# The three-part bf16 split of Q and K moved from VectorE to GpSimd in a pipelined Sinkhorn-attention encoder block

## The chip, the cores and the metric

One NeuronCore of one Trainium2 chip runs the whole program, on 64 images in one launch. The metric is the device time of that launch in microseconds (us), lower is better.

## What is computed

Each image becomes 274 tokens of width 192: 196 patch embeddings, one class token, and 77 text tokens. The block then adds an attention layer and a feed-forward layer. The attention takes a Sinkhorn plan (three rounds of row and column log-sum-exp) in place of a softmax. Cut to what matters:

```python
h = tokens(x, txt)                                  # [B, 274, 192]
hn = layernorm(h)
q, k, v = heads(hn @ Wq + bq), heads(hn @ Wk + bk), heads(hn @ Wv + bv)   # 12 heads of 16
scores = einsum('bhsd,bhtd->bhst', q, k) / 4
attn = sinkhorn(scores, rounds=3) * 274             # exp(scores + u + v)
h = h + layernorm(attn @ v @ Wo + bo + hn) * g + b
h = h + W1 @ gelu(W0 @ layernorm(h))                # with masks of mixed widths
```

Scores are needed at nearly fp32 precision. The kernel gets it from bf16 matmuls: q and k are each written as a sum of three bf16 numbers (`part[0]` is the value rounded to bf16, `part[1]` the rounded remainder, `part[2]` the rest), and the six products that matter are stacked along the contraction (`Q_BLOCKS`, `K_BLOCKS`), 96 rows deep.

## The kernel before

**Stages and passes.** Work is a software pipeline over images. A pass handles four of them at once: the stage "late" of image n-1 (feed-forward), "back" of n (second half of attention), "mid" of n+1 (scores, the first Sinkhorn rounds) and "front" of n+2 (embedding, layernorm, Q, K and V projections, and the split). There are 67 passes, 64 images and the ends; most are run by a hardware loop whose body holds two passes, so every second pass is followed by the jump back.

**Order.** Nothing is scheduled by a tool. Each engine runs its own list `one_pass(p)`, written out by hand, in order, and the engines meet at semaphores. TensorE puts results into four PSUM banks `work0` to `work3`, taken in turn by the jobs in `JOBS` ("Q_0" is the first half of Q, "K_1" the second half of K, "V_t" values, "G_c" the feed-forward's first matmul); `wait_full` waits for a job's bank, and the engine that reads it frees it with `work_free`. Score tiles go through four more banks.

**The end of a pass, around the change.** TensorE's list ends with the last third of the score tiles of round 2 (`score_tiles(p, 2, ...)`, 27 tiles), and in between them `h4(0)` to `h4(2)` (L532, 24 matmuls each, they wait for the weights `w_a`), the projections Q_0, Q_1, K_0, K_1 (L671) and V_0 to V_2. The next pass opens with the six G jobs (L633), two turns T4 (L545, L547), and then the first score tiles of the next image (L521), which wait until its stacks have landed. VectorE's list over the same stretch is `first_half_weights` (L1009 to L1015, writes `w_a`), `take_qk` (L1173, PSUM to the fp32 tile `qk_f` with bias and scale), `split_qk` (L1187 to L1191, four instructions for each of Q_0, Q_1, K_0, K_1) and `values` (L1201). SyncE waits for `parts_ready` of Q_0 and Q_1, issues six DMAs that copy the parts into `q_stack`, waits for K_0 and K_1, and issues six into `k_stack` (L400); all its DMAs, the image's load among them, go through that one queue. GpSimd does small work once a pass: three reciprocal square roots (L446), `h2b_sb` (L456), three copies (L472), and `hbo_next`, `hlb_next` (L479), which in its list are the last of a pass.

```python
                    for t, (stack, blocks) in enumerate(((q_stack, Q_BLOCKS), (k_stack, K_BLOCKS))):
                        sp.wait_ge(parts_ready, 4 * p.front + 2 * t + 2)
                        for i, part in enumerate(blocks):
                            sp.dma_start(stack[D * i:D * i + D, p.front_parity, :, :],
                                         qk_parts[:, t, part, :, :]).then_inc(stacked, 16)
```

Of the kernel before, what the change touches and what calls it, by code (L numbers as in the profile page):

```python
# [38 lines left out]
ALU = mybir.AluOpType  # L39
# [9 lines left out]
S = 274  # L49
# [42 lines left out]
LINKS = {"front": 2 + 4 * 3, "mid": 10 + 2 * GROUPS, "back": 14 - 2 * GROUPS}  # L92
# [80 lines left out]
def early_fusion_kernel(nc, x, txt, tok_w, tok_b, cls, wq, wk, wv, wo, bq, bk, bv, bo, ln_g, ln_b,  # L173
                        w_fc, b_fc, w_proj, b_proj, alpha_e, alpha_r, out):
    B = x.shape[0]
    with ExitStack() as ctx:
        def sb(name, shape, dt=F32):
            return ctx.enter_context(nc.sbuf_tensor(name, shape, dt))
# [42 lines left out]
        qk_r = sb("qk_r", [HALF, SP])  # L221
# [73 lines left out]
        parts_ready = sem("parts_ready")  # L295
        stacked = sem("stacked")
# [110 lines left out]
        def _(pool):  # L407
# [41 lines left out]
            def one_pass(p):  # L449
# [23 lines left out]
                if p.front is not None:  # L473
# [3 lines left out]
                    for dst, src, bias in ((hbo_next, hn_sb, bo_sb), (hlb_next, h_sb, ln_b_sb)):  # L477
                        for c, rows in WIDE:
                            nc.gpsimd.tensor_tensor(dst[0:rows, c, :], src[0:rows, c, :],  # L479
                                                    spread(bias, rows, c.stop - c.start),  # L480
                                                    ALU.add).then_inc(next_ready, 1)

# [382 lines left out]
        def _(dve):  # L865
# [302 lines left out]
            def take_qk(p, name, m, bias, scale):  # L1168

                if p.front is not None:  # L1170
                    job = f"{name}_{m}"
                    bank = wait_full(dve, p, job)
# [3 lines left out]

            def split_qk(p, name, m):

                if p.front is None:
                    return  # L1180
                i = 2 * (name == "K") + m
                wait_emptied(dve, p, f"{name}_{m}")
                if i == 0:

                    wait(dve, stacked, 16 * 2 * NBLK * p.front)
                part = [qk_parts[:, i // 2, n, m, 0:S] for n in range(PARTS)]
                step(p, "front", nc.vector.tensor_copy(part[0], qk_f[:, i, 0:S]))  # L1187
                step(p, "front", nc.vector.tensor_tensor(qk_r[:, 0:S], qk_f[:, i, 0:S], part[0],  # L1188
                                                         ALU.subtract))
                step(p, "front", nc.vector.tensor_copy(part[1], qk_r[:, 0:S]))  # L1190
                nc.vector.tensor_tensor(part[2], qk_r[:, 0:S], part[1], ALU.subtract)\  # L1191
                    .then_inc(parts_ready, 1)
# [14 lines left out]
            def one_pass(p):  # L1207
# [50 lines left out]
                split_qk(p, "Q", 0)  # L1258
# [3 lines left out]
                split_qk(p, "Q", 1)  # L1262
                take_qk(p, "K", 0, bk_sb, 1.0)
                split_qk(p, "K", 0)
# [3 lines left out]
                split_qk(p, "K", 1)  # L1268
# [63 lines left out]
```

## Time and profile before

| | us |
|---|---|
| runs of the kernel before | 5099.05, 5113.81, 5120.25 (median 5113.81) |
| span of the profiled execution, first to last instruction | 5096.3 |
| what lies around the span | 2.8 to the lowest run, 17.5 to the median |
| TensorE busy, matmuls | 4537.6 (89%) |
| VectorE busy | 3337.7 (65%) |
| ScalarE busy | 3132.6 (61%) |
| GpSimd busy | 600.8 (12%) |
| TensorE's clock granted, mean | 0.925 of full |

The profile is of one execution; times in it are counted from its first instruction. Busy shares are means over a span in which every engine has stretches of waiting and stretches without any. Matmuls overlap one another, so a row of several gives the time from the first start to the last end. The clock granted to TensorE has two levels, 1.2 and 2.4 GHz, shown as 0.5 and 1.0.

### The profile page before, as it was taken

The numbers are of one execution on the slowest core, as the hardware profiler recorded it, in microseconds if no ns is written. First come the engines' busy times: TensorE is split into PE (matmuls) and PEld (weight loads), VectorE is DVE, ScalarE is ACT, GpSimd is POOL, SyncE is SP. The second block draws the span as 40 slices with busy tenths as digits, with TensorE's granted clock in tenths as the row PEclk, the third lists the DMA queues.
The fourth block names the chain that finished last, engine by engine and source line by source line (L and its number), as shares of the span: only waits on it lengthen the run. The fifth ranks groups of instructions, "written<-read, shape, count | busy, mean of one in ns | idle before, by whom it ended". The sixth has DMA issues, their size and how long they took to land.

```text
span 5096.3 us, 128373 instructions
## 1 busy us (share of the span) xinstructions
PE 4537.6 (89%) x41344; PEld 2660.1 (52%) x41344; DVE 3337.7 (65%) x11759; ACT 3132.6 (61%) x12033; POOL 600.8 (12%) x863
## 2 busy tenths in 40 slices
PE   4898989988999889899899998998998989988998
PEld 2455555555555555555555555555555555555554
DVE  6666667666676666676666766766666667666664
ACT  3666666666666566666566666666665666666664
POOL 1011011010110110111101101101011011011110
PEclk7999999999999999999999999999999999999999
DMA  1110111111111101111111111011110111110110
GB/s 45 33 36 22 36 36 22 35 30 27 37 24 33 37 22 36 36 22 35 27 31 37 22 35 37 22 35 31 27 35 22 35 36 22 35 37 22 35 30 8
DMA packets 133086, 156.14 MB, mean 31 GB/s; under 512 B 21841, under 2 KB 123698, under 8 KB 132306
## 3 DMA queue, kind: packets, MB, share of 16 engines
q1 hardware_dynamic: 132306, 146.40, 13.7%
q8 instruction: 409, 6.70, 0.6%
q14 instruction: 371, 3.04, 0.3%
HBM read 45.28 MB, written 13.47 MB: 12 GB/s over the span
## 4 chain that ended last, share of the span: by engine, by line
PE 45%; DVE 26%; issue 13%; ACT 6%; POOL 4%; DMA 3%; SPq 2%; DVEq 0%; ACTq 0%; POOLq 0%
PE work L532 16%; PE score L521 8%; ACT G L788 6%; PE work L643 5%; PE work L633 5%; DMA k_stack<-qk_parts 3%; PE work L606 3%; PE work L671 3%; DVE neg_r L937 2%; SPq L400 2%; POOL h2b_sb L456 2%; DVE hn_sb L1133 2%; DVE neg_c L937 2%; DVE qk_r L1188 2%; PE work L545 2%
## 5 line engine op out<-in xcount | busy, mean ns | idle before, releaser
L788 ACT ACTIVATE PL<-score 128x274 f32<-128x274 f32 x1728 | 669.5, 404 | 806.5 <-PE score L521 737.4
L788 ACT ACTIVATE G<-score,neg_c 128x274 f32<-128x274 f32 x1728 | 823.7, 490 | 491.8 <-DVE neg_c L937 484.8
L788 ACT ACTIVATE junk<-score,neg_r 128x274 bf16<-128x274 f32 x1728 | 824.5, 489 | 92.9 <-DVE neg_r L937 87.4
L937 DVE TENSOR_REDUCE neg_c<-score 128x1 f32<-128x274 f32 x1728 | 657.0, 434 | 311.5 <-PE score L521 281.4
L937 DVE TENSOR_REDUCE neg_r<-score 128x1 f32<-128x274 f32 x1728 | 682.1, 438 | 259.8 <-PE score L521 257.1
L521 PE MATMUL score<-k_stack,q_stack 96*128 96x274 bf16 (+1 forms) x3072 | 717.3, 305 | 104.1 <-DMA k_stack<-qk_parts 66.4
L532 PE MATMUL work<-PL,w_a 128*32 128x274 f32 x9216 | 691.7, 438 | 18.0 <-DVE w_a L1015 13.7
L633 PE MATMUL work<-h2T,w_sb 96*128 96x274 f32 x1536 | 454.8, 462 | 105.4 <-issue 104.8
L446 POOL TENSOR_TENSOR rstd_b<-mv_b,minus_half 128x3 f32<-128x3 f32 x64 | 55.5, 867 | 4068.4 <-DVE mv_b L1083 4068.4
L521 PEld LDWEIGHTS score<-k_stack,q_stack 96*128 96x128 bf16 (+1 forms) x3072 | 254.6, 99 | 463.9 <-issue 225.8
L633 PEld LDWEIGHTS work<-h2T,w_sb 96*128 96x128 f32 x1536 | 340.7, 226 | 221.9 <-issue 135.2
L532 PEld LDWEIGHTS work<-PL,w_a 128*32 128x32 f32 x9216 | 297.9, 118 | 292.9 <-issue 95.9
L521 PE MATMUL score<-q_stack,k_stack 99*128 99x274 bf16 x1536 | 347.6, 288 | 102.9 <-ACT G L788 82.4
L643 PE MATMUL work<-w_sb,gT 128*128 128x192 f32 (+1 forms) x2304 | 401.7, 329 | 0.8 <-ACT gT L821 0.8
L1031 DVE RECIPROCAL recip<-work 128x12 f32<-128x12 f32 x192 | 43.5, 227 | 527.8 <-PE work L547 527.7
L788 ACT ACTIVATION_READ_ACCUMULATOR PL<-score 128x1 f32 x1728 | 362.0, 209 | 0.0
L788 ACT ACTIVATION_READ_ACCUMULATOR junk<-score,neg_r 128x1 f32 x1728 | 354.0, 205 | 0.0
L788 ACT ACTIVATION_READ_ACCUMULATOR G<-score,neg_c 128x1 f32 x1728 | 351.9, 204 | 0.0
L643 PEld LDWEIGHTS work<-w_sb,gT 128*128 128x128 f32 (+1 forms) x2304 | 318.6, 159 | 54.7 <-issue 1.4
L532 PE MATMUL work<-G,w_b 128*32 128x274 f32 x4608 | 330.9, 423 | 0.0
L521 PEld LDWEIGHTS score<-q_stack,k_stack 99*128 99x128 bf16 x1536 | 138.0, 97 | 330.0 <-ACT G L788 249.2
L532 PE MATMUL work<-G,v_w 128*32 128x274 f32 x4608 | 307.1, 399 | 0.0
(141 smaller groups left out, 6669.9 us busy)
## 6 DMA issues: line engine op xcount, KB each, us to landing
q_stack<-qk_parts SPq DMA_DIRECT2D x384, 108.0 KB, 3.5
k_stack<-qk_parts SPq DMA_DIRECT2D x384, 108.0 KB, 3.9
x_sb<-in_x SPq DMA_DIRECT2D x64, 588.0 KB, 4.7
out_tokens<-out_sb SPq DMA_DIRECT2D x64, 192.0 KB
h_sb<-in_txt SPq DMA_DIRECT2D x64, 44.2 KB
q_stack<-log_rows SPq DMA_DIRECT2D x64, 18.0 KB
k_stack<-log_rows SPq DMA_DIRECT2D x64, 18.0 KB
h_sb<-in_txt SPq DMA_DIRECT2D x64, 13.5 KB
```

What stands on the lines that cost most here:

```text
L400: sp.dma_start(stack[D * i:D * i + D, p.front_parity, :, :], qk_parts[:, t, part, :, :]).then_inc(stacked, 16)
L456: nc.gpsimd.tensor_tensor(h2b_sb[0:rows, c, :], h2_sb[0:rows, c, :], spread(b1_sb, rows, c.stop - c.start), ALU.add).then_inc(h2b_ready, 1)
L521: last = nc.tensor.matmul(score[r][:, 0:S], still[:, h, P * c:P * c + P], move[:, h, 0:S], start=True, stop=True)
L532: last = nc.tensor.matmul(bank[32 * j:32 * j + 32, 0:S], weights(i), matrix[:, k, :], start=(c == 0), stop=(c == 2))
L545: nc.tensor.transpose(bank[:, P * c:P * c + P], rows[:, g, P * c:P * c + P], ident[:])
L606: last = nc.tensor.matmul(bank[0:ROWS[t], 0:E], ctxT[:, g, P * t:P * t + ROWS[t]], wo_sb[:, g, :], start=(g == 0), stop=(g == GROUPS - 1))
L633: last = nc.tensor.matmul(bank[:, 0:S], w0_sb[:, half, P * c:P * c + P], h2T[:, half, :], start=(half == 0), stop=(half == 1))
L643: last = nc.tensor.matmul(bank[0:ROWS[t], 0:E], gT[:, c, P * t:P * t + ROWS[t]], w1_sb[:, c, :], start=(c == 0), stop=(c == HC - 1))
L671: last = nc.tensor.matmul(bank[0:HALF, 0:S], w[:, half, m, :], hnT[:, half, 0:S], start=(half == 0), stop=(half == 1))
L788: nc.scalar.activation(dst, score[slot % RING][:, 0:S], ACT.Exp, accum_out=total[:, col:col + 1], **bias).then_inc(score_free[slot % RING], 1)
L937: nc.vector.tensor_reduce((neg_r, neg_c)[which][:, col:col + 1], score[slot % RING][:, 0:S], op=ALU.max, axis=AX_X, negate=True).then_inc( ...
L1133: last = nc.vector.tensor_scalar(dst[0:rows, t, :], src[0:rows, t, :], mv[0:rows, t, 0:1], rstd[0:rows, t:t + 1], ALU.subtract, ALU.mult)
```

## The change

The four calls of `split_qk` leave VectorE's list and come to the end of GpSimd's, behind `hlb_next`, in the order Q_0, Q_1, K_0, K_1. The four arithmetic instructions of a split stay, with one difference: the remainder is written back into `qk_f`, in place, where VectorE wrote it to a tile of its own (`qk_r`, which is gone). Two small GpSimd instructions of one element (`pool_fence`) are added ahead of the two copies of each split. GpSimd's own steps wait for each other through a new semaphore `split_step`. VectorE's `take_qk` now waits until GpSimd has finished all splits of the image before, since it writes into `qk_f`.

```diff
-LINKS = {"front": 2 + 4 * 3, "mid": 10 + 2 * GROUPS, "back": 14 - 2 * GROUPS}
+LINKS = {"front": 2, "mid": 10 + 2 * GROUPS, "back": 14 - 2 * GROUPS}
...
+                    for name in "QK":
+                        for m in range(2):
+                            split_qk(p, name, m)
+
+            def split_qk(p, name, m):
+
+                i = 2 * (name == "K") + m
+                wait_emptied(pool, p, f"{name}_{m}")
+                if i == 0:
+                    wait(pool, stacked, 16 * 2 * NBLK * p.front)
+                f = qk_f[:, i, 0:S]
+                part = [qk_parts[:, i // 2, n, m, 0:S] for n in range(PARTS)]
+                before = 12 * p.front + 3 * i
+                nc.gpsimd.tensor_tensor(pool_fence[:], pad_one[:], pad_one[:], ALU.add)
+                nc.gpsimd.tensor_copy(part[0], f).then_inc(split_step, 1)
+                pool.wait_ge(split_step, before + 1)
+                nc.gpsimd.tensor_tensor(f, f, part[0], ALU.subtract).then_inc(split_step, 1)
+                pool.wait_ge(split_step, before + 2)
+                nc.gpsimd.tensor_tensor(pool_fence[:], pad_one[:], pad_one[:], ALU.add)
+                nc.gpsimd.tensor_copy(part[1], f).then_inc(split_step, 1)
+                pool.wait_ge(split_step, before + 3)
+                nc.gpsimd.tensor_tensor(part[2], f, part[1], ALU.subtract).then_inc(parts_ready, 1)
...
+                    wait(dve, parts_ready, 4 * p.front)
                     bank = wait_full(dve, p, job)
...
-                step(p, "front", nc.vector.tensor_copy(part[0], qk_f[:, i, 0:S]))
-                step(p, "front", nc.vector.tensor_tensor(qk_r[:, 0:S], qk_f[:, i, 0:S], part[0],
-                                                         ALU.subtract))
-                step(p, "front", nc.vector.tensor_copy(part[1], qk_r[:, 0:S]))
-                nc.vector.tensor_tensor(part[2], qk_r[:, 0:S], part[1], ALU.subtract)\
-                    .then_inc(parts_ready, 1)
```

What stands in the lists, first on VectorE, in the loop's body, from the first `take_qk` of a pass (row L1173 with `bq_sb`) through the second one to the weights `w_a`. Before:

```order
L1173 TENSOR_SCALAR qk_f<-work,bq_sb 96x274 [waits work_full3]
L323 REGISTER_ALU [waits work_free3]
L1187 CAST qk_parts<-qk_f 96x274 [waits stacked]
...
L1188 TENSOR_TENSOR qk_r<-qk_f,qk_parts 96x274 [waits vector_step_front]
...
L1190 CAST qk_parts<-qk_r 96x274 [waits vector_step_front]
...
L1191 TENSOR_TENSOR qk_parts<-qk_r,qk_parts 96x274 [waits vector_step_front]
...
L1173 TENSOR_SCALAR qk_f<-work,bq_sb 96x274 [waits work_full1]
...
L1009 RECIPROCAL w_a<-sigma 128x8 [waits score_free3]
```

And after the change, in the same place:

```order
L1196 TENSOR_SCALAR qk_f<-work,bq_sb 96x274 [waits work_full3,parts_ready]
L327 REGISTER_ALU [waits parts_ready]
L1196 TENSOR_SCALAR qk_f<-work,bq_sb 96x274 [waits work_full1]
...
L1031 RECIPROCAL w_a<-sigma 128x8 [waits score_free3]
L1034 TENSOR_SCALAR sigma_rest<-sigma,pad_one 128x1
```

The four rows of the split are gone from between the two takes; the same happens behind the other three takes, and the order of the rest is the same.

Then GpSimd, at the end of a pass in the loop's body. Before, the last instruction of a pass, `hlb_next`, is followed by the next pass's `rstd_b`:

```order
L479 TENSOR_TENSOR hbo_next<-hn_sb,bo_sb 18x192
L479 TENSOR_TENSOR hlb_next<-h_sb,ln_b_sb 128x384
L479 TENSOR_TENSOR hlb_next<-h_sb,ln_b_sb 18x192
L162 UNCONDITIONAL_BRANCH
L162 ISA
L446 TENSOR_TENSOR rstd_b<-mv_b,minus_half 128x3 [waits var_ready_b]
```

After the change, the first split (of Q_0) stands behind `hlb_next`, and the second begins behind it:

```order
L479 TENSOR_TENSOR hlb_next<-h_sb,ln_b_sb 18x192
...
L323 REGISTER_ALU [waits work_free3]
L495 TENSOR_TENSOR pool_fence<-pad_one 128x1 [waits stacked]
L496 CAST qk_parts<-qk_f 96x274
...
L498 TENSOR_TENSOR qk_f<-qk_f,qk_parts 96x274 [waits split_step]
...
L500 TENSOR_TENSOR pool_fence<-pad_one 128x1 [waits split_step]
L501 CAST qk_parts<-qk_f 96x274
...
L503 TENSOR_TENSOR qk_parts<-qk_f,qk_parts 96x274 [waits split_step]
...
L495 TENSOR_TENSOR pool_fence<-pad_one 128x1 [waits work_free1]
```

Six GpSimd instructions for each of the four splits, in one line one behind the other. The lists of TensorE, ScalarE and SyncE hold the same instructions in the same order as before.

## Rows read from the trace of the kernel before

**Rows 1.** The page: span, and the chain that ended last, by line.
```profile
span 5096.3 us, 128373 instructions
...
PE work L532 16%; PE score L521 8%; ACT G L788 6%; PE work L643 5%; PE work L633 5%; DMA k_stack<-qk_parts 3%; PE work L606 3%; PE work L671 3%; DVE neg_r L937 2%; SPq L400 2%; POOL h2b_sb L456 2%; DVE hn_sb L1133 2%; DVE neg_c L937 2%; DVE qk_r L1188 2%; PE work L545 2%
```

**Rows 2.** Waits of TensorE: us in total, times, longest us.
```profile
PE work L633 <- issue: 104.8, 29, 4.1
...
PE score L521 <- DMA k_stack<-qk_parts: 66.4, 35, 11.0
```

**Rows 3.** Timeline of VectorE, pass A: start, us, line, tiles.
```profile
2537.65 0.50 DVE L1173 TENSOR_SCALAR qk_f<-work,bq_sb 96x274 f32<-96x274 f32 x1 [4.98 <-PE work L671]
...
2540.83 0.23 DVE L1015 TENSOR_SCALAR w_a<-mask,sigma_rest 128x4 f32<-128x4 f32 x1
...
2545.48 0.49 DVE L1173 TENSOR_SCALAR qk_f<-work,bk_sb 96x274 f32<-96x274 f32 x1
...
2546.16 0.29 DVE L1187 CAST qk_parts<-qk_f 96x274 bf16<-96x274 f32 x1
...
2547.30 0.44 DVE L1191 TENSOR_TENSOR qk_parts<-qk_r,qk_parts 96x274 bf16<-96x274 f32 x1
```

**Rows 4.** Timeline of SyncE's queue, pass A, then pass B.
```profile
2542.91 3.83 SPq L400 DMA_DIRECT2D q_stack<-qk_parts  x6
2547.77 3.76 SPq L400 DMA_DIRECT2D k_stack<-qk_parts  x6
...
2622.93 5.40 SPq L400 DMA_DIRECT2D k_stack<-qk_parts  x6
```

**Rows 5.** Timeline of TensorE, pass A.
```profile
2541.30 1.59 PE L532 MATMUL work<-PL,w_a 128*32 128x274 f32 x24
...
2544.01 1.16 PE L671 MATMUL work<-hnT,wk_sb 96*96 96x274 f32 x4
...
2545.78 1.57 PE L532 MATMUL work<-PL,w_a 128*32 128x274 f32 x24
2547.29 5.82 PE L633 MATMUL work<-h2T,w_sb 96*128 96x274 f32 x24
...
2555.37 0.64 PE L521 MATMUL score<-k_stack,q_stack 96*128 96x274 bf16 x4 [1.33 <-DMA k_stack<-qk_parts]
```

**Rows 6.** Timeline of TensorE, pass B, across the loop's jump.
```profile
2626.02 9.03 PE L633 MATMUL work<-h2T,w_sb 96*128 96x274 f32 x24 [3.50 <-issue]
...
2635.92 0.64 PE L521 MATMUL score<-k_stack,q_stack 96*128 96x274 bf16 x4
```

**Rows 7.** Timeline of VectorE: the next layernorm output after pass A, after pass B.
```profile
2603.10 2.11 DVE L1133 TENSOR_SCALAR hn_sb<-h_sb,mv_f,rstd_f 128x192 f32<-128x192 f32 x3 [0.18 <-POOL rstd_f L446]
...
2683.75 2.04 DVE L1133 TENSOR_SCALAR hn_sb<-h_sb,mv_f,rstd_f 128x192 f32<-128x192 f32 x3
```

**Rows 8.** GpSimd's groups by form: count, busy us, mean ns.
```profile
L456 POOL TENSOR_TENSOR h2b_sb<-h_sb,b_sb 128x384 f32<-128x384 f32 x64 | 63.9, 998 | 210.6 <-DVE h_sb L1119 210.6
...
L472 POOL COPY hbo_cur<-hbo_next 128x576 f32<-128x576 f32 x64 | 42.3, 661 | 0.0
...
L456 POOL TENSOR_TENSOR h2b_sb<-h_sb,b_sb 18x192 f32<-18x192 f32 x64 | 37.3, 583 | 0.0
L470 POOL TENSOR_TENSOR pool_fence<-pad_one 128x1 f32<-128x1 f32 x64 | 12.3, 192 | 0.0
```

**Rows 9.** Line L1015, VectorE: ns min/median/max, first and last start.
```profile
L1015 DVE TENSOR_SCALAR w_a<-mask,sigma_rest x192: 229/229/1081, 114.8 to 5033.1; 128x4 f32<-128x4 f32 x192
```

**Rows 10.** Windows of 4.8 us after the first scores; behind POOL: PEclk, DMA share, GB/s.
```profile
368.40:373.20 4.80, 4.04 (x31) 1.65 (x31) 1.87 (x7) 2.41 (x9) 0.00 (x0) 0.64 0.26 99
...
2555.20:2560.00 4.80, 4.63 (x66) 2.42 (x70) 3.42 (x10) 3.66 (x14) 0.00 (x0) 1.00 0.17 68
...
4740.80:4745.60 4.80, 4.25 (x39) 1.88 (x39) 2.20 (x7) 2.77 (x10) 0.00 (x0) 0.64 0.24 94
```

**Rows 11.** Timeline of TensorE, in one such stretch.
```profile
2400.28 2.85 PE L532 MATMUL work<-G,w_b 128*32 128x274 f32 x24
```

More of the change, by code:

```diff
@@ L220, in early_fusion_kernel @@
         qk_f = sb("qk_f", [HALF, 4, SP])
-        qk_r = sb("qk_r", [HALF, SP])
         qk_parts = sb("qk_parts", [HALF, 2, PARTS, 2, SP], BF16)
@@ L295, in early_fusion_kernel @@
         parts_ready = sem("parts_ready")
+        split_step = sem("split_step")
         stacked = sem("stacked")
@@ L1175, in take_qk @@
                         .then_inc(work_free[BANK[job]], 1)
[L1177 to L1186, printed above, removed]
-                step(p, "front", nc.vector.tensor_copy(part[0], qk_f[:, i, 0:S]))
-                step(p, "front", nc.vector.tensor_tensor(qk_r[:, 0:S], qk_f[:, i, 0:S], part[0],
-                                                         ALU.subtract))
-                step(p, "front", nc.vector.tensor_copy(part[1], qk_r[:, 0:S]))
-                nc.vector.tensor_tensor(part[2], qk_r[:, 0:S], part[1], ALU.subtract)\
-                    .then_inc(parts_ready, 1)
             def values(p, t):
@@ L1257, in one_pass @@
                 take_qk(p, "Q", 0, bq_sb, D ** -0.5)
-                split_qk(p, "Q", 0)
                 take_qk(p, "Q", 1, bq_sb, D ** -0.5)
@@ L1261, in one_pass @@
                 values(p, 0)
-                split_qk(p, "Q", 1)
                 take_qk(p, "K", 0, bk_sb, 1.0)
-                split_qk(p, "K", 0)
                 first_half_weights(p, 2)
@@ L1267, in one_pass @@
                 values(p, 1)
-                split_qk(p, "K", 1)
                 values(p, 2)
```

## The prediction

> **What bounds the kernel now.** First I read the page's chain of what ended last [rows 1]. TensorE's lines lead it, but three entries belong to the split: the line L1188 of VectorE, SyncE's issues (L400) and the landing of `k_stack<-qk_parts`, together 7% of the span. So the split is on the chain in some stretches, although VectorE is busy only 65% of the time. Next, TensorE's own waits [rows 2]: it waited 35 times, 66.4 us, for K's parts to land, and 29 times, 104.8 us, for nothing but "issue", at the first matmul of a pass. There are 64 images; so about every second pass ends one way, and every second the other.
>
> The timelines show the two kinds. Pass A goes on inside the loop's body. Count from the start of Q_0's take (2537.65) as 0. VectorE ends K_1's split at 10.09, and four instructions took 1.58 us for it [rows 3]; SyncE issues K's six DMAs from 10.12 to 13.88 [rows 4]; TensorE has meanwhile done the G and T4 jobs and waits 1.33 us for the last landing, with the first scores at 17.72 [rows 5]. That is 3.84 us after the last issue. In pass A every us by which K's split ends later is a us more, with no cover at all. Pass B stands before the loop's jump: TensorE gets its next instruction 3.50 us late, then 24 matmuls take 9.03 us in place of 5.82 (half clock), and the scores start without a wait for a DMA [rows 5, 6]. K's last issue there ended at 2628.33 [rows 4]; with the same 3.84 us it landed at 2632.2, and scores began at 2635.92: 3.7 us of cover.
>
> Does a late start of scores come back later in a pass? From the first scores to the next `hn_sb` it is 47.73 us behind A and 47.83 behind B [rows 5 to 7], though B started scores some 5 us later in its pass. What is late there stays late.
>
> **What is removed.** Four times 1.58 us on VectorE, 6.3 us a pass. I cost this gain at nothing. K_1's matmuls end at 2545.17 (rel. 7.52) and its take starts at 7.83 already [rows 3, 5]; the take stands behind `first_half_weights(2)`, which waits for ScalarE, not behind a split. TensorE's jobs in this stretch follow each other without idle time [rows 5], so Q and K are not projected earlier. At most 0.3 us of K_1's take is to be won.
>
> **What is added.** 24 GpSimd instructions a pass, in one line. Prices [rows 8]: a two-input instruction took 998 ns for 384 elements and 583 for 192, so 2.16 ns an element and 0.17 fixed: 0.76 us for 274. A copy of 576 took 661 ns; with the same fixed part that is 0.86 ns an element, 0.40 for 274. No row shows a GpSimd copy that rounds to bf16, or a subtraction with a bf16 input; I take them at these prices. The one-element instruction took 0.19. A split: 2 x 0.19 + 2 x 0.40 + 2 x 0.76 = 2.70 us. Its three waits on its own results are not in it. Consecutive GpSimd rows overlap by a few hundredths and so hide part; the nearest row of a hand-over is the 0.18 us from GpSimd to VectorE [rows 7], so 3 x 0.18 gives 3.25 as the upper end, and 2.5 the lower, if the small instructions hide in the others. I take 2.70, near the rows that carry nearly all of it.
>
> The Trainium skill, "GPSIMD Engine Reference", section 3.1, has GpSimd 1.96 times as slow as VectorE on a two-input add of 2048 elements. With VectorE's 0.44 us [rows 3] that would be 0.86 instead of 0.76, and 0.8 us more for the four splits; by it the sum below would be 25 us higher. I keep to the rows, whose sizes are nearer.
>
> The line: Q_0's take ends at 0.50, GpSimd starts 0.18 later. Q_1 and K_0 are ready before GpSimd is, so it runs back to back, and is free for K_1 at 0.68 + 3 x 2.70 = 8.8. K_1's take ends at 8.3 or, if held up (below), up to 9.2, plus 0.18. So K_1's parts are ready between 11.5 and 12.1; I take 11.7, against 10.09. **Pass A: +1.6 us.** Ends: take not held up and a split of 2.5 gives 8.5 + 2.5 = 11.0, +0.9; splits of 3.25 give 13.7, +3.6. Q's parts are ready at 6.1, 0.8 later; its issues end by 9.9, before K's start, so SyncE's queue adds nothing. `take_qk`'s new wait is for splits of one pass ago: nothing. The image's load behind K's DMAs is wanted a whole pass later.
>
> **The port.** `w_a`'s last instruction normally takes 229 ns and up to 1081 [rows 9]; the long ones are those beside GpSimd's L479. So VectorE is held up by running GpSimd work, by up to 0.85 us. Now two of three `w_a` per pass, at 2540.83 and just ahead of 2545.48 [rows 3], will lie beside splits. On each waits TensorE's next L532, at 2541.30 and 2545.78, some 0.2 to 0.3 us behind its `w_a` [rows 3, 5]. In pass A this delay of TensorE vanishes in its longer wait for the DMA. In B it is exposed: 0 to 1.7 us. Much of a split is small instructions and hand-overs with gaps, and there is about 0.2 us of slack at each; I take 0.3.
>
> The Trainium skill, "SBUF — State Buffer", section "SBUF: two separate sides", calls the pair of ports that GpSimd and VectorE share an exclusive lock, held for a whole instruction. By it each `w_a` waits at most for one subtraction, 0.76 us, and B's upper end would be 1.5; the rows' 1.7 stands. It speaks against this change all the same.
>
> **The clock.** After its wait in pass A TensorE's granted clock falls at times. I took a window over the first scores of 31 passes A: 18, of which the first and the last are shown, have a mean of 0.64, and 13, like the one shown between, have 1.00 [rows 10]; where it fell, 24 matmuls took 2.85 us in place of 1.59 [rows 5, 11], 1.3 us. The wait now grows from 1.3 to some 2.9 us, nearer to the 3.5 of pass B, behind which the clock was low and 24 matmuls cost 3.2 us more [rows 5, 6]. I take it that the other 13 fall as well: 13 x 1.3 = 17 us. Ends: 0, and all 31 at 3.2: 99 - 23 = 76 us.
>
> **Sum.** 31 passes A x 1.6 = 50; clock 17; 30 passes B x 0.3 = 9; for B passes with less cover than the one shown, 3. Together +79 us. The profiled execution's 5096.3 us of span become 5175; with the 17.5 us between span and median of the runs, 5193.
>
> **The rivals.**
> - *GpSimd's split is dearer* (3.2 us or more: rounding copies, bf16 inputs, waits), and the clock falls for longer. 31 x 3.6 + 76 + up to 51 = 239 us at most, 5353; its middle is about 5270. For it: none of the mixed types has a row. Against: 2.16 ns an element is a steady price.
> - *It is hidden.* K's landing is bound by the transfers, not by the issues: Q's and K's six DMAs follow each other closely [rows 4], and with K's later they share less. If the 3.84 us fall by 1.2, A loses only 0.4 us: 31 x 0.4 + 9 = 21 us, 5135. Against: it needs a third of the landing time.
> - *Faster, by the loop's jump.* In B the 3.50 us of "issue" begin within 1 us of the time at which K's DMAs are issued [rows 4, 6]. If the instructions come through the same DMA engines and K's traffic starts 1.6 us later, they may come earlier. If the stall halves (1.75) and the clock then stays up (3.2), 30 x 4.95 = 149 us are won, 5193 - 149 = 5044. It decides from 79 / 30 = 2.6 us a jump. Against: Q's DMAs move later too and take the same place. The matter of VectorE's relief alone has no wait of TensorE to shorten.
>
> **How the numbers follow.** My forecast has 0.60, the dearer split 0.22, hidden 0.13, faster 0.05. Faster and slower by over 0.5% is 26 us, about what a measurement here tells from no change: below 5088, above 5139. The forecast's low end, 31 x 0.9 = 28 us and nothing else, is 5142 and still slower. So slower 0.82, the same 0.13, faster 0.05. The range goes from 5140 (leaving the faster case and most of the hidden one out) to 5300 (the dearer split without its extreme).
>
> **What would show it.** In the profile after: GpSimd busy 600.8 + 64 x 4 x 2.7 = about 1290 us, VectorE some 380 us less (64 x 6.3 us, less the gaps in it); in pass A K_1's parts ready about 11.7 us behind Q_0's take, the wait for `k_stack<-qk_parts` some 50 us more in total, mean clock a little below 0.925; in pass B the "issue" wait unchanged, and `w_a` instructions of 0.4 to 1 us where 0.23 stood. The prediction is wrong if a split takes under 2.3 or over 3.3 us, if the time from K's last issue to the scores changes by more than 0.5 us, or if the wait at the jump moves.

## The result, and the profile after

Six runs of each: before 5110.56 us (5099.05 to 5120.25), after 5136.32 us (5130.81 to 5137.11). The ratio is 1.0055, 95% interval 1.004 to 1.007: slower by 26 us, with an interval clear of no change. The forecast was 5193 us, with 5140 as the low end. The direction was right, the size was three times too large.

The profiled executions are 39 us apart (5096.3 and 5135.4 us of span). That of before was the fastest of its runs and that of after the slowest, so some 13 of the 39 us are the spread of the runs. The steps below are checked against the 39.

First the page of the changed kernel. Its chain, by line, answers to [rows 1]; the busy times stand above it.

```profile
span 5135.4 us, 129257 instructions
...
PE 4551.5 (89%) x41344; PEld 2654.3 (52%) x41344; DVE 2991.0 (58%) x10735; ACT 3133.2 (61%) x12033; POOL 1229.9 (24%) x2399
...
PE work L554 17%; PE score L543 8%; PE work L655 5%; PE work L665 5%; PE work L693 3%; ACT G L810 3%; PE work L628 3%; DVE neg_c L959 3%; DMA k_stack<-qk_parts 3%; DVE neg_r L959 2%; SPq L400 2%; POOL qk_f L498 2%; POOL h2b_sb L456 2%; DVE hn_sb L1155 2%; PE work L567 2%
```

`POOL qk_f L498` stands where `DVE qk_r L1188` stood, with the same 2%. VectorE lost 347 us of work and GpSimd gained 629; TensorE's share is unchanged. So the place of the split on the path was taken over by a slower engine.

GpSimd's groups by form in the changed kernel (count, busy us, mean ns), to be held against the prices taken from [rows 8]:

```profile
L498 POOL TENSOR_TENSOR qk_f<-qk_f,qk_parts 96x274 f32<-96x274 f32 x256 | 180.0, 703 | 20.5
L503 POOL TENSOR_TENSOR qk_parts<-qk_f,qk_parts 96x274 bf16<-96x274 f32 x256 | 179.8, 702 | 20.5
L501 POOL CAST qk_parts<-qk_f 96x274 bf16<-96x274 f32 x256 | 104.6, 408 | 0.0
L496 POOL CAST qk_parts<-qk_f 96x274 bf16<-96x274 f32 x256 | 104.5, 408 | 0.0
L500 POOL TENSOR_TENSOR pool_fence<-pad_one 128x1 f32<-128x1 f32 x256 | 49.4, 193 | 20.1
```

A subtraction takes 703 ns (forecast 760), a rounding copy 408 (400). Next GpSimd's timeline in one pass A: the first instruction of the line, the first of the second split, and the last one, of K_1.

```profile
2559.86 0.19 POOL L495 TENSOR_TENSOR pool_fence<-pad_one 128x1 f32<-128x1 f32 x1 [5.55 <-DVE qk_f L1196]
...
2562.55 0.18 POOL L495 TENSOR_TENSOR pool_fence<-pad_one 128x1 f32<-128x1 f32 x1
...
2569.94 0.70 POOL L503 TENSOR_TENSOR qk_parts<-qk_f,qk_parts 96x274 bf16<-96x274 f32 x1
```

A split takes 2562.55 - 2559.86 = 2.69 us. Q_0's take began at 2559.20, so K_1's parts are ready at 11.44 (forecast 11.7), where they were ready at 10.09 before. What SyncE does with them, pass A and then pass B, answers to [rows 4]:

```profile
2565.30 3.84 SPq L400 DMA_DIRECT2D q_stack<-qk_parts  x6
2570.67 3.77 SPq L400 DMA_DIRECT2D k_stack<-qk_parts  x6
...
2647.22 5.21 SPq L400 DMA_DIRECT2D k_stack<-qk_parts  x6
```

And TensorE's timeline at the same two places, which answers to [rows 5, 6]:

```profile
2562.78 1.59 PE L554 MATMUL work<-PL,w_a 128*32 128x274 f32 x24
...
2568.78 5.82 PE L655 MATMUL work<-h2T,w_sb 96*128 96x274 f32 x24
...
2577.86 0.64 PE L543 MATMUL score<-k_stack,q_stack 96*128 96x274 bf16 x4 [2.32 <-DMA k_stack<-qk_parts]
2578.43 2.15 PE L554 MATMUL work<-G,w_b 128*32 128x274 f32 x24
...
2648.50 8.72 PE L655 MATMUL work<-h2T,w_sb 96*128 96x274 f32 x24 [3.10 <-issue]
...
2658.09 0.64 PE L543 MATMUL score<-k_stack,q_stack 96*128 96x274 bf16 x4
```

In pass A the last K issue ends at 2574.44 and scores start 3.42 us later, not 3.84. In pass B the instructions come 3.10 us late, not 3.50. TensorE's waits over the whole span, which answer to [rows 2]:

```profile
PE score L543 <- DMA k_stack<-qk_parts: 97.3, 35, 12.1
PE work L655 <- issue: 93.7, 29, 3.6
...
PE work L554 <- DVE w_a L1037: 19.7, 32, 1.4
```

The last of these waits was this before:

```profile
PE work L532 <- DVE w_a L1015: 13.7, 29, 1.4
```

The wait for K's stack grew by 31 us (forecast 50), and the wait at the jump fell by 11 (forecast: unchanged). The page's table of DMA issues says why the first grew less. Its columns are count, KB each and the median us from issue to landing. Before:

```profile
q_stack<-qk_parts SPq DMA_DIRECT2D x384, 108.0 KB, 3.5
k_stack<-qk_parts SPq DMA_DIRECT2D x384, 108.0 KB, 3.9
```

After:

```profile
q_stack<-qk_parts SPq DMA_DIRECT2D x384, 108.0 KB, 3.6
k_stack<-qk_parts SPq DMA_DIRECT2D x384, 108.0 KB, 3.5
```

A K copy lands 0.4 us sooner when it is issued later behind Q's.

The clock, in a window over the first scores of a pass A as in [rows 10]; the number behind POOL's is the granted clock:

```profile
376.80:381.60 4.80, 3.71 (x29) 1.58 (x30) 1.83 (x6) 2.10 (x8) 0.00 (x0) 0.64 0.33 109
...
2577.86:2582.66 4.80, 4.80 (x46) 2.18 (x50) 2.99 (x10) 3.53 (x13) 0.00 (x0) 0.65 0.14 54
```

All 31 such windows are below 1.00 now (18 before). The second belongs to the same pass as the window at 1.00 in [rows 10]: its 24 matmuls of L554 from `G` and `w_b` take 2.15 us, where the same group, at L532, took 1.59 before. The mean clock is 0.918 (0.925).

**The means over all passes.** A single pass of each kind can mislead, so I read the same points in the timelines of all passes of the loop's body, 28 of kind A and 29 of kind B, counted from each pass's Q_0 take, and took means. "Pair" is A's period plus B's. The other columns: when SyncE's first Q issue and first K issue start in A; from the last K issue to the first scores; when the scores start in A; TensorE's wait ahead of them; when the scores start in B. The kernels below `after` are those of the experiments; they stand here once, since each of them is read from this table.

```text
              A: Q issue  K issue  last K->scores  scores  wait | B: scores | pair
before          5.26      10.12      3.99          17.88   1.48 |   22.76   | 156.13
after           6.10      11.46      3.42          18.64   2.30 |   22.41   | 157.04
q_pool          6.39      10.33      4.73          18.81   2.48 |   22.42   | 157.18
k_pool          5.26      11.25      3.43          18.44   2.03 |   23.16   | 156.86
dve_late        5.26      11.68      3.42          18.86   2.46 |   22.72   | 157.57
pool_late       6.09      12.54      3.49          19.78   3.45 |   21.59   | 157.71
q_early         3.98      10.12      3.77          17.65   1.25 |   22.74   | 155.47
k_early         5.26       9.50      4.85          18.18   1.78 |   23.45   | 156.86
early_dve       3.98       8.97      4.46          17.25   0.85 |   23.11   | 154.75
early_pool      3.91       9.28      4.10          17.20   0.87 |   22.99   | 154.93
```

From before to after, K is issued 1.34 us later, its last landing comes 0.57 us sooner behind the last issue, and scores start 0.76 us later in A. From A's scores to the next `hn_sb` it is 0.43 us longer (49.02 against 48.59); single passes before show 47.7 to 47.8 us there where the window above is at full clock and 49.1 to 49.2 where it is low, so this is the clock. B starts scores 0.35 us earlier. The pair is 0.91 us longer; 31 pairs give 28 us. Comparing the start of each image's Q_0 take in both traces, 8.5 of the 39 us arise in the first five images, where the pipeline fills, 28 over the next 58, and 2.6 behind the last.

### The profile page after: what moved, and what is told of

It reads as the page before. It is cut to its first block, busy times and chain, and to the rows that moved or that the text cites. A ratio compares the mean times of both kernels' runs of the same rounds, so it can differ in the third digit from the quotient of the medians.

```text
span 5135.4 us, 129257 instructions
## 1 busy us (share of the span) xinstructions
PE 4551.5 (89%) x41344; PEld 2654.3 (52%) x41344; DVE 2991.0 (58%) x10735; ACT 3133.2 (61%) x12033; POOL 1229.9 (24%) x2399
## 3 DMA queue, kind: packets, MB, share of 16 engines
q1 hardware_dynamic: 132306, 146.40, 12.6%
## 4 chain that ended last, share of the span: by engine, by line
PE 48%; DVE 21%; issue 12%; POOL 10%; ACT 4%; DMA 3%; SPq 2%; POOLq 0%; DVEq 0%; ACTq 0%
PE work L554 17%; PE score L543 8%; PE work L655 5%; PE work L665 5%; PE work L693 3%; ACT G L810 3%; PE work L628 3%; DVE neg_c L959 3%; DMA k_stack<-qk_parts 3%; DVE neg_r L959 2%; SPq L400 2%; POOL qk_f L498 2%; POOL h2b_sb L456 2%; DVE hn_sb L1155 2%; PE work L567 2%
## 5 line engine op out<-in xcount | busy, mean ns | idle before, releaser
L810 ACT ACTIVATE junk<-score,neg_r 128x274 bf16<-128x274 f32 x1728 | 823.7, 489 | 136.1 <-DVE neg_r L959 130.9
L543 PE MATMUL score<-k_stack,q_stack 96*128 96x274 bf16 (+1 forms) x3072 | 724.0, 309 | 134.8 <-DMA k_stack<-qk_parts 97.3
L554 PE MATMUL work<-PL,w_a 128*32 128x274 f32 x9216 | 689.6, 437 | 24.3 <-DVE w_a L1037 19.7
L655 PE MATMUL work<-h2T,w_sb 96*128 96x274 f32 x1536 | 457.3, 463 | 94.3 <-issue 93.7
L554 PEld LDWEIGHTS work<-PL,w_a 128*32 128x32 f32 x9216 | 292.0, 118 | 307.3 <-issue 98.1
L554 PE MATMUL work<-G,w_b 128*32 128x274 f32 x4608 | 333.0, 424 | 0.0
L554 PE MATMUL work<-G,v_w 128*32 128x274 f32 x4608 | 307.4, 399 | 0.0
```

Of the source, the lines that this page charges most:

```text
L543: last = nc.tensor.matmul(score[r][:, 0:S], still[:, h, P * c:P * c + P], move[:, h, 0:S], start=True, stop=True)
L554: last = nc.tensor.matmul(bank[32 * j:32 * j + 32, 0:S], weights(i), matrix[:, k, :], start=(c == 0), stop=(c == 2))
L655: last = nc.tensor.matmul(bank[:, 0:S], w0_sb[:, half, P * c:P * c + P], h2T[:, half, :], start=(half == 0), stop=(half == 1))
L810: nc.scalar.activation(dst, score[slot % RING][:, 0:S], ACT.Exp, accum_out=total[:, col:col + 1], **bias).then_inc(score_free[slot % RING], 1)
```

## The experiments

**Theories.** The first theory is the prediction's own: scores in A start a fixed time behind K's last issue, so only K_1's readiness counts. The second: Q's and K's twelve copies of 108 KB go through the same transfers back to back, and the time of the last landing is set either by when Q's began or by when K's began, whichever gives the later time. Each experiment was timed in five rounds against the kernel before, on the same chip.

### One stack's splits on each engine

`q_pool` keeps K's two splits on VectorE, `k_pool` keeps Q's two there. The rest is as after the change. `q_pool`:

```diff
+ON_POOL = ("Q_0", "Q_1", )
+ON_DVE = ("K_0", "K_1", )
...
-                    for name in "QK":
-                        for m in range(2):
-                            split_qk(p, name, m)
+                    for job in ON_POOL:
+                        split_qk(p, job[0], int(job[2]))
```

Here `split_dve`, VectorE's four instructions of before, stands in the same places as before for the jobs in `ON_DVE`, and SyncE waits for either engine's count. In `k_pool` the two lists are exchanged.

> Only Q's two splits are on GpSimd; K's stay on VectorE. Q's parts should be ready about 6.1 us after Q_0's take (before 5.24), K's at 10.1 as before. Theory 1 (K's last landing is set by how much of Q's copy is still under way when K's copy is issued): K's issue now stands only 4.0 us behind Q's, so from K's last issue to the scores it takes longer than the 3.99 us of before, 4.3 to 4.8, and passes A start scores 0.3 to 0.7 us later: 5120 to 5140. Rival (only the time at which K's parts are ready counts): scores as before, 5105 to 5115.

> Only K's two splits are on GpSimd; Q's stay on VectorE. Q's parts ready at 5.24 as before, K's at about 11.2. Theory 1: the gap between the two issues is widest, 6 us, and the landing takes 3.4 us or less from K's last issue, so scores of passes A start at 18.3 to 18.5 (before 17.88, with the whole change 18.64): 5118 to 5134. Rival (the landing keeps its 3.99 us): 18.95 and about 5145.

Measured: `q_pool` 5134.03 us, ratio 1.0053 (1.0039 to 1.0066); `k_pool` 5127.77, 1.0043 (1.0029 to 1.0056). Both lie in the ranges expected by the second theory. SyncE's queue and TensorE's first scores in a pass A of `q_pool`, with Q_0's take at 2557.21:

```profile
2563.59 3.84 SPq L410 DMA_DIRECT2D q_stack<-qk_parts  x6
2567.54 3.76 SPq L410 DMA_DIRECT2D k_stack<-qk_parts  x6
```

```profile
2576.04 0.64 PE L553 MATMUL score<-k_stack,q_stack 96*128 96x274 bf16 x4 [2.52 <-DMA k_stack<-qk_parts]
```

K's issues start 1.13 us earlier than after the change (10.33 against 11.46), and the scores start 0.17 us later (18.81 against 18.64). K_1's readiness is not what sets them here; what is later than after the change is Q's start (6.39 against 6.10). From K's last issue to the scores it is 4.73 us, against the fixed 3.84 of the prediction. In `k_pool` Q starts as before and K late, and scores start at 18.44.

Moving either stack alone costs nearly what moving both does (1.0053 and 1.0043 against 1.0055).

A rule can be drawn from the means: scores in A start at the later of Q's first issue plus 12.6 us and K's first issue plus 7.2. Its two constants were fitted to the runs of this section and the next, so they don't test it. Before, that is the later of 17.86 and 17.32; after, of 18.70 and 18.66; `q_pool` 18.99 and 17.53; `k_pool` 17.86 and 18.45. Measured 17.88, 18.64, 18.81 and 18.44. So by this rule K's parts had half a us of slack behind Q's transfers before, and the change used it up; Q's start, later by 0.84 us, gives after the change the same time as K's, 18.70.

`k_pool` also says something of the clock. TensorE's wait ahead of A's scores is longer there than before (2.03 against 1.48), and yet 24 of 31 windows over the first scores are at 1.00, where 13 were before; from A's scores to `hn_sb` it is 47.95 us. A longer wait alone does not bring the low clock.

### Lateness without GpSimd, and more lateness with it

`dve_late` is the kernel before, with K_1's split delayed on VectorE by three subtractions whose result nobody reads, and V's third take moved ahead of it. `pool_late` is the kernel after, with three more copies on GpSimd ahead of K_1's split.

```diff
+                if i == 3:
+                    for r in range(LATE):
+                        step(p, "front", nc.vector.tensor_tensor(qk_r[:, 0:157], qk_f[:, i, 0:157],
+                                                                 qk_f[:, i, 0:157], ALU.subtract))
```

```diff
+                if i == 3:
+                    for r in range(POOL_EXTRA):
+                        nc.gpsimd.tensor_copy(spare[:, r, :], f)
```

> The kernel before, with VectorE doing all splits, and K_1's parts made as late as in the changed kernel (about 11.4 us) by three extra VectorE subtractions of 96x157 on qk_r ahead of them; V_2's take moved ahead of the split. GpSimd does nothing new. Theory 1 (lateness of K's parts is the whole cost): scores of A at 18.4 to 18.7, time 5120 to 5138. Rival (GpSimd's use of the shared port and its waits cost the time): 5105 to 5115.

> The changed kernel with three extra GpSimd copies of 96x274 ahead of K_1's split, which make K's parts about 1.05 us later still (12.5). Theory 1: Q's copy no longer overlaps K's, nothing more is given back, so A's scores start 1.05 us later, and B's stay covered: 31 x 1.05 = 33 us more than the changed kernel, 5165 to 5172. Rival (lateness is half given back, as it was from before to the changed kernel): 5150 to 5158. Rival (clock stretches move the time by steps): anything from 5136 to 5200 that doesn't match 1.05 us a pair of passes.

Measured: `dve_late` 5155.58, 1.0097 (1.0082 to 1.0113); `pool_late` 5161.55, 1.0107 (1.0091 to 1.0122). The start of scores follows the rule in both: the later of 17.86 and 18.88 for `dve_late`, measured 18.86; of 18.69 and 19.74 for `pool_late`, measured 19.78. TensorE's waits in `pool_late`:

```profile
PE score L557 <- DMA k_stack<-qk_parts: 136.1, 37, 12.7
...
PE work L669 <- issue: 86.5, 30, 3.4
```

Another 1.1 us of lateness in A adds 39 us to the wait for K's stack (136.1 against 97.3), but only 25 us to the time; B starts its scores 0.8 us earlier, and the wait at the jump falls to 86.5. The time lies between the two ranges that had been expected, in neither. `dve_late` shows that lateness costs without any split on GpSimd; it came out some 17 to 35 us above what I had expected for it, and 19 above the kernel after, with scores only 0.22 later in A, some 7 us over 31 pairs. Scores in B start 0.31 later than after the change (22.72 against 22.41), which is some 10 us more. Its pairs take 157.0 to 158.9 us where those of after nearly all take 157.0; what sets that is not settled (see the open points).

### Issuing the copies sooner

If the start of Q's transfers binds, the copies of `part[0]` and `part[1]` could leave as soon as these exist. `early_dve` does so on the kernel before for both stacks, `q_early` for Q's alone, `k_early` for K's alone; `early_pool` does so on the kernel after. The order of the copies changes, not their number.

```diff
-                        sp.wait_ge(parts_ready, 4 * p.front + 2 * t + 2)
-                        for i, part in enumerate(blocks):
-                            sp.dma_start(stack[D * i:D * i + D, p.front_parity, :, :],
-                                         qk_parts[:, t, part, :, :]).then_inc(stacked, 16)
+                        for part in range(PARTS):
+                            if part < 2:
+                                sp.wait_ge(split_step, 12 * p.front + 6 * t + 4 + 2 * part)
+                            else:
+                                sp.wait_ge(parts_ready, 4 * p.front + 2 * t + 2)
+                            for i in (i for i, n in enumerate(blocks) if n == part):
+                                sp.dma_start(stack[D * i:D * i + D, p.front_parity, :, :],
+                                             qk_parts[:, t, part, :, :]).then_inc(stacked, 16)
```

That is `early_pool`; the others wait for VectorE's own count of steps in the same places.

> The kernel before, VectorE splits, but Q's six copies are issued part by part, as soon as each part of Q_1 is written, so the first goes out about 4.05 us after Q_0's take where it was 5.26. K's copies as before. Theory (from the runs so far: in passes A the scores start at the later of Q's first issue + 12.6 us and K's first issue + 7.2 us): the later of 16.65 and 17.3, so 17.3 where it was 17.88; 31 x 0.55 = 17 us less, and less low clock behind it: 5075 to 5095. Rival (K's readiness alone sets the scores): 5105 to 5112.

> The kernel before, but K's six copies are issued part by part (the first about 8.85 us after Q_0's take in place of 10.12), Q's as before. Theory: the later of 5.26 + 12.6 = 17.86 and 8.85 + 7.2 = 16.05, so scores at 17.9 as before and no change: 5100 to 5115. Rival (K's readiness sets the scores): 1.0 to 1.3 us earlier, 5060 to 5080.

> The kernel before with both Q's and K's copies issued part by part. Theory: the later of 4.05 + 12.6 = 16.65 and 16.1; TensorE is done with what comes before at 16.4, so its wait in passes A goes from 1.48 to about 0.3 us: 31 x 1.2 = 37 us, and the low clock behind the wait (18 passes, 1.3 us) mostly goes too: 5045 to 5075. Rival (the transfers are as slow from wherever they start, for instance because early ones hold up instruction loading at the loop's jump): passes B lose 0.5 to 1 us each and the sum is 5080 to 5110.

> The changed kernel (all four splits on GpSimd) with both Q's and K's copies issued part by part. Q_1's first part is ready about 3.9 us after Q_0's take, K_1's at 9.3, K's last part at 11.4. Theory: the later of 3.95 + 12.6 = 16.55, 9.35 + 7.2 = 16.55 and the last part's issue at about 12 + 3.8: the same as with VectorE's splits, so GpSimd's slowness costs nothing here: within 10 us of the kernel with VectorE's splits and the same issue, 5045 to 5080. Rival (a GpSimd split costs time through the port or TensorE's w_a wait whatever the copies do): 15 us or more above it.

Measured, each against the kernel before: `q_early` 5072.16, 0.9921 (0.9908 to 0.9935). `k_early` 5121.54, 1.0022 (1.0013 to 1.0031). `early_dve` 5049.77, 0.9878 (0.9861 to 0.9895). `early_pool` 5056.02, 0.9890 (0.9874 to 0.9906). The last two lie in their ranges; `q_early` is 3 us faster than its range, and `k_early`, where no change was expected, 6 us slower than its own.

Q's copies alone gain 38 us, K's alone lose 11. That is the second theory's order, and the opposite of what a kernel bound by K_1's readiness would show. Only 0.23 us of what `q_early` gains in a pair is the earlier start of A's scores; the stretch from there to `hn_sb` is 0.44 us shorter (48.15 against 48.59), with 22 of 31 windows at full clock where 13 were. Its first two waits:

```profile
PE work L637 <- issue: 102.1, 29, 3.6
...
PE score L525 <- DMA k_stack<-qk_parts: 58.0, 35, 10.1
```

In `k_early` scores in A start even later (18.18 against 17.88), and the wait at the jump grows:

```profile
PE work L637 <- issue: 119.6, 29, 4.5
...
PE score L525 <- DMA k_stack<-qk_parts: 77.4, 35, 11.6
```

Both together gain most. SyncE's queue and the first scores in a pass A of `early_pool`, with Q_0's take at 2517.87:

```profile
2521.78 4.79 SPq L404 DMA_DIRECT2D q_stack<-qk_parts  x6
2527.16 3.82 SPq L404 DMA_DIRECT2D k_stack<-qk_parts  x6
```

```profile
2535.31 0.64 PE L547 MATMUL score<-k_stack,q_stack 96*128 96x274 bf16 x4 [1.10 <-DMA k_stack<-qk_parts]
```

Q's first issue stands at 3.91, where it stood at 5.26 before and at 6.10 after. TensorE's waits in it:

```profile
PE work L659 <- issue: 102.2, 30, 3.7
...
PE score L547 <- DMA k_stack<-qk_parts: 45.8, 35, 10.5
```

The wait for K's stack is halved against after (45.8 against 97.3). The granted clock in the windows over A's first scores is 1.00 in 30 of 31 (29 of 31 in `early_dve`), where after had none. With this edit the two engines differ by 6 us, and the intervals overlap: here GpSimd's slower split costs nothing that these runs can tell. `early_dve` and `early_pool` are both faster than both kernels of the case.

The rule does not hold for these to the same precision. It gives 17.3 for `q_early`, 17.9 for `k_early`, 16.6 for `early_dve` and 16.5 for `early_pool`; measured 17.65, 18.18, 17.25 and 17.20. It misses by 0.3 to 0.7 us, where the change itself moved A's scores by 0.76. So the order of the cases is shown, and that Q's start counts; the two constants are not a law. That copies issued part by part leave gaps in the transfers would be one reason; no run tests it.

### Half the bytes

`half_before` and `half_after` are the two kernels with all twelve copies cut to the first six heads. The stacks of the other six heads are zero, so their scores are missing from the output. Only two instructions are added, which zero the stacks once. With the bytes the number of source partitions is halved as well.

```diff
-                            sp.dma_start(stack[D * i:D * i + D, p.front_parity, :, :],
-                                         qk_parts[:, t, part, :, :]).then_inc(stacked, 16)
+                            sp.dma_start(stack[D * i:D * i + D, p.front_parity, 0:HH, :],
+                                         qk_parts[0:HALF // 2, t, part, :, :]).then_inc(stacked, 16)
```

> The kernel before, with each of the twelve copies of parts cut to the first six heads (half the bytes; the other six heads of both stacks hold zeros, so their scores are left out of the computation). Theory (K's last landing is bound by the transfers): K's parts land before TensorE is done with T4 at 16.4, so the wait for them in passes A is gone: 31 x 1.5 us and the low clock behind it (18 x 1.3): 5030 to 5055. Rival (landing is bound by the issues and a fixed delay of 3.8 us): the wait stays, 5100 to 5115.

> The changed kernel with the same halved copies (six heads left out of the scores). Theory: with no backlog left, K's 1.34 us count in full where they are not under cover: last issue at 15.2, landing about 2 us later, scores at 17.2 to 17.4 against 16.4 in the halved kernel before: 31 x 0.9 = 28 us more than it, 5055 to 5090. Rival (GpSimd's lateness is hidden by something else): within 8 us of it.

Measured: `half_before` 4980.03, 0.9745 (0.9731 to 0.9758); `half_after` 5017.94, 0.9815 (0.9801 to 0.9828). The page's line of K's copies in `half_before`, and two of TensorE's waits:

```profile
k_stack<-qk_parts SPq DMA_DIRECT2D x384, 54.0 KB, 2.3
```

```profile
PE work L633 <- issue: 83.2, 29, 3.1
...
PE score L521 <- DMA k_stack<-qk_parts: 12.6, 3, 8.1
```

The wait for K's stack, 66.4 us and 35 times in [rows 2], is down to 12.6 us, 3 times. And in `half_after`:

```profile
PE work L655 <- issue: 80.0, 31, 3.1
...
PE score L543 <- DMA k_stack<-qk_parts: 41.4, 35, 10.7
...
PE work L554 <- DVE w_a L1039: 29.5, 55, 1.4
```

```profile
2516.46 0.64 PE L543 MATMUL score<-k_stack,q_stack 96*128 96x274 bf16 x4 [0.67 <-DMA k_stack<-qk_parts]
```

The last K issue ends at 2514.67 there, so the scores start 1.79 us behind it, against 3.42 after the change with whole copies. That alone could be the smaller copy's own shorter time. What speaks for the second theory is how the landing moves with K's issue: in the means over passes A the last K copy lands 15.53 us behind Q_0's take in `half_before` and 16.89 in `half_after`, 1.36 later for an issue 1.34 later. With whole copies it lands at 17.76 before and 18.52 after: 0.76 later for the same 1.34. With halved copies K's lateness reaches the landing in full, with whole ones a little over half of it does.

Both times missed their ranges. `half_before` beat its expectation by 50 us: the wait at the jump fell as well, by 22 us, and scores in B start 0.93 us earlier (21.83 against 22.76), which I had not counted. `half_after` came out 37 us below its range. In this pair the change costs 38 us instead of 26. Only a part of that is the landing, for which TensorE waits 29 us more; it also waits 20 us more for `w_a` (29.5 against 9.8) and 18 us more for `hn_sb` (57.8 against 39.9), while scores in B start 1.09 us earlier. So the two prices can't be compared by the landings alone.

### The shared port

`pool_shadow` is the kernel before, with GpSimd doing the 24 instructions of the changed kernel beside VectorE, on tiles of its own that nobody reads. So VectorE's splits and GpSimd's run at the same time.

```diff
+                    for i, job in enumerate(("Q_0", "Q_1", "K_0", "K_1")):
+                        wait_emptied(pool, p, job)
+                        f, g = spare[:, 0, 0:S], spare[:, 1 + i, 0:S]
...
+                        nc.gpsimd.tensor_copy(part[0], f).then_inc(split_step, 1)
+                        pool.wait_ge(split_step, before + 1)
+                        nc.gpsimd.tensor_tensor(g, f, part[0], ALU.subtract).then_inc(split_step, 1)
```

> The kernel before, VectorE doing the splits, and GpSimd doing the same 24 instructions beside it on tiles of its own, with the changed kernel's waits; nothing uses its results. Theory (GpSimd's work costs nothing by itself; only the times at which the copies are issued count): 5100 to 5118. Rival (VectorE's w_a and casts are held up by GpSimd at the shared port): Q's and K's parts 0.3 us or more later and w_a too, 5125 or more.

Measured: 5235.65, 1.0245 (1.0231 to 1.0259). The expectation was wrong by over 100 us. VectorE's groups by form, two lines of before and then three of `pool_shadow`:

```profile
L1188 DVE TENSOR_TENSOR qk_r<-qk_f,qk_parts 96x274 f32<-96x274 f32 x256 | 113.0, 442 | 8.8
...
L1190 DVE CAST qk_parts<-qk_r 96x274 bf16<-96x274 f32 x256 | 77.5, 303 | 8.7
```

```profile
L1205 DVE TENSOR_TENSOR qk_r<-qk_f,qk_parts 96x274 f32<-96x274 f32 x256 | 167.4, 654 | 8.8
L1207 DVE CAST qk_parts<-qk_r 96x274 bf16<-96x274 f32 x256 | 166.8, 652 | 8.8
...
L1032 DVE TENSOR_SCALAR w_a<-mask,sigma_rest 128x4 f32<-128x4 f32 x192 | 124.8, 650 | 6.7
```

And TensorE's first line of waits:

```profile
PE work L549 <- DVE w_a L1032: 161.9, 128, 2.1
```

The first subtraction of a split takes VectorE 654 ns where 442 was its time before, the second rounding copy 652 where 303. The other two instructions of the four are held up less: the first copy takes 328 ns (298), the last subtraction 551 (441). TensorE waits 128 times for `w_a` where it waited 29 times, 13.7 us, before, and 32 times, 19.7 us, after; the stacks' copies are late too, K's first issue in A starts at 13.21 in the mean where 10.12 was. So running GpSimd work does hold VectorE up, and badly, when both split at once. In the changed kernel it costs little, because VectorE has little left beside the splits: of its 192 last `w_a` instructions 60 take about 0.30 us and 60 about 0.41, beside running splits, where 0.23 was the time, and the 63 of over 1 us stand beside L479 as they did before. The Trainium skill, "SBUF — State Buffer", section "SBUF: two separate sides", calls the pair of ports that the two engines share an exclusive lock: whichever starts first has it for the whole instruction, and "the other fully blocks". It names this for VectorE instructions in a two-port mode or with two SBUF inputs. This run agrees with it as far as it goes: a copy's delay of 349 ns is of the order of what is left of a 703 ns instruction when one arrives at a random time.

## Why the prediction was right in direction and wrong in size

**VectorE's relief is worth nothing: right.** VectorE has 347 us less work, and none of TensorE's waits shown above that got shorter is one for VectorE. The takes stand behind TensorE's projections, as before; TensorE's L554 at 2562.78 starts 3.58 behind Q_0's take, where 3.65 was its place (2541.30 less 2537.65 in [rows 3, 5]).

**The split takes 2.70 us, K_1's parts are ready at 11.7: right** (2.69 and 11.44). With them the rival of the dearer split, given 0.22, falls. The factor of 1.96 that the Trainium skill, "GPSIMD Engine Reference", section 3.1, gives for an add of 2048 elements was further off here than the rows: measured 703 against 442 ns, 1.6.

**The port costs 0.3 us a pass in B: right that it is small, and smaller still over the whole span.** The line of `w_a` in the changed kernel, ns min/median/max, answers to [rows 9]:

```profile
L1037 DVE TENSOR_SCALAR w_a<-mask,sigma_rest x192: 229/409/1079, 116.6 to 5072.4; 128x4 f32<-128x4 f32 x192
```

The median went from 229 to 409 ns, as foreseen, but TensorE waited only 6 us more for it in all (19.7 against 13.7), against 9 in the sum.

**"That is 3.84 us after the last issue. In pass A every us by which K's split ends later is a us more": wrong, and this is the step that failed.** I had taken the time from K's last issue to the scores as a fixed latency. It was the tail of a queue that Q's transfers had filled. It fell from 3.99 to 3.42 us in the mean, so A lost 0.76 us, not 1.6: 24 us, not 50. `q_pool` (K early, scores late), `q_early` against `k_early`, and the halved copies show it from three sides. The prediction named two signs of being wrong that both came: the time from K's last issue to the scores changed by more than 0.5 us in the mean, and the wait at the jump moved. The trace of before could have warned: in the pass B that the prediction reads, the last K copy landed at 2630.73, 2.40 us behind the last issue's end and not 3.84, and over all passes B the mean is 2.41, where it is 3.87 in A. The rival "It is hidden" had the right step, with twice its size: the landing fell by 0.57, not by 1.2. That its 5135 us is so near the measured 5136 is a coincidence of terms.

**The clock: right in number, its reason not shown.** I had all passes A fall to the low level, and they did; 0.43 us a pair, 13 us, against 17. But I had tied it to the longer wait, and `k_pool`, with a wait of 2.03 us, has 24 of 31 windows at full clock.

**Pass B untouched but for the port: wrong, in my favour.** Scores in B start 0.35 us earlier, not 0.3 to 0.4 later, which is 10 us won where 12 were charged. The instructions at the jump come sooner: 93.7 us in all against 104.8. The rival "faster, by the loop's jump" had the sign of this and, with 149 us, some fourteen times its size.

**Not in the sum at all:** the fill of the pipeline and its end, 11 us. There the passes lack some of their stages, and I had counted the loop's passes alone.

The sum by the measured terms: 24 + 13 - 10 + 11 = 38, against 39.1 between the spans. The forecast's was 50 + 17 + 12 = 79. The terms are counted for 31 pairs, one of which lies in the fill already, so that the sum closes to a few us and no better. The median's 26 is below the 39 because of which runs were profiled.

**What stays open.**
- What sets the wait at the jump. It falls when copies are halved (83.2, 80.0 us) or start later (93.7 after, 86.5 in `pool_late`) and rises when K's come early (119.6 in `k_early`), but `k_pool` has 116.9 and `dve_late` 103.7, with K's copies later than before in both. That copy traffic bears on it is shown by the halved copies; by which order of events, is not.
- Why the pairs lock. After the change 28 of 31 pairs take 156.9 to 157.2 us. So do 23 in `k_pool` and 25 in `q_pool`, whose copies start at other times, while before 10 do and most others lie between 154.6 and 156.6. So a part of the 26 us is that the pairs no longer fall below 157.0, and small differences in lateness do not add up one to one. In `k_pool`, whose pairs cost as much as those of after with A's clock high, the loss sits elsewhere: scores in B start 0.40 us later than before, and TensorE waits 54.9 us for `hn_sb` where 42.2 was the sum before and 42.3 after. That stretches of low clock line up differently with the passes is a guess; no run tests it.
- Whether K_1's split alone on VectorE beside GpSimd's others would be worth anything: not tried.

## What to carry to other kernels

When an engine waits for a transfer, don't take the time behind the last issue as a latency: look whether earlier transfers are still running, and ask whose start binds, by moving one at a time. Here work moved off an engine for which nothing waited longer gained nothing, and cost what the slower engine added on the path, less what was queued there anyway. Issue each copy as soon as its own piece exists: here that gave 1.1 to 1.2%, more than the choice of engine is worth in either direction.

## What was not expected of the hardware

- VectorE and GpSimd doing elementwise work at the same time hold each other up: 442 to 654 ns for VectorE's first subtraction and 303 to 652 for its second copy in `pool_shadow`, 627 for GpSimd's second copy where it is 408 in the changed kernel, and 2.45% of the kernel's time.
- The wait for instructions behind the loop's jump depends on the copies: 3.6 us in the mean (104.8 / 29) with 108 KB each, 2.9 (83.2 / 29) with 54 KB.
- A copy of 108 KB among twelve lands in 3.5 to 3.9 us (median), one of 54 KB in 2.3, at the same issue time of 3.7 to 3.8 us for six. With halved copies the last landing followed K's issue in full (1.36 us for 1.34), with whole ones a little over half (0.76).
